# A third load buffer for fc1's weight dequantization, with its intermediate in PSUM

## The edit

The f32 intermediate of the dequantization moves from two SBUF buffers (`B_dqf`) to three PSUM banks that are idle in this stage (`P[4]`, `P[5]`, `PS`). The SBUF that this frees holds a third buffer for the integers and a third for the scales, and there is a third semaphore. Units go round three buffers in place of two: unit `k` waits for the copy and the subtraction of unit `k - 3`, and its load is issued after the copy instruction of unit `k - 3`. The order of the instructions on every engine stays as it was.

```diff
-    B_dqq = [sb(f"B_dqq{i}", 184320 + i * 2048, [128, 512], I32) for i in range(2)]
-    B_dqs = [sb(f"B_dqs{i}", 188416 + i * 2048, [128, 512], F32) for i in range(2)]
-    B_dqf = [sb(f"B_dqf{i}", 192512 + i * 2048, [128, 512], F32) for i in range(2)]
+    B_dqq = [sb(f"B_dqq{i}", [184320, 186368, 192512][i], [128, 512], I32) for i in range(3)]
+    B_dqs = [sb(f"B_dqs{i}", [188416, 190464, 194560][i], [128, 512], F32) for i in range(3)]
...
-    ldq = [Sem(nc, es, f"ldq{i}") for i in range(2)]
+    ldq = [Sem(nc, es, f"ldq{i}") for i in range(3)]
...
+        PD1 = [P[4], P[5], PS]
...
-            if k < 2:
+            if k < 3:
...
-                vector.wait_ge(ldq[k % 2].h, dq_ld[k])
-                if k >= 2:
-                    vector.wait_ge(ac.h, ac_cp1[k - 2])
-                    vector.wait_ge(ve.h, ve_dq[k - 2])
-                i = vector.scalar_tensor_tensor(B_dqf[k % 2][:], B_dqq[k % 2][:], -128.0,
-                                                B_dqs[k % 2][:], ALU.add, ALU.mult)
+                vector.wait_ge(ldq[k % 3].h, dq_ld[k])
+                if k >= 3:
+                    vector.wait_ge(ac.h, ac_cp1[k - 3])
+                    vector.wait_ge(ve.h, ve_dq[k - 3])
+                i = vector.scalar_tensor_tensor(PD1[k % 3][:, 0:512], B_dqq[k % 3][:], -128.0,
+                                                B_dqs[k % 3][:], ALU.add, ALU.mult)
...
-                i = scalar.activation(A_w1h[:, dst], B_dqf[k % 2][:], AF.Copy)
+                i = scalar.activation(A_w1h[:, dst], PD1[k % 3][:, 0:512], AF.Copy)
                 ac.inc(i)
                 ac_cp1[k] = ac.n
-                if k + 2 < 8 * ND:
-                    fb2, g2 = (k + 2) // ND, (k + 2) % ND
-                    rd(scalar, ldq[k % 2], B_dqq[k % 2][:],
+                if k + 3 < 8 * ND:
+                    fb2, g2 = (k + 3) // ND, (k + 3) % ND
+                    rd(scalar, ldq[k % 3], B_dqq[k % 3][:],
                        q1_h[g2 * 128:(g2 + 1) * 128, fb2 * 512:(fb2 + 1) * 512])
-                    dq_ld[k + 2] = rd(scalar, ldq[k % 2], B_dqs[k % 2][:],
+                    dq_ld[k + 3] = rd(scalar, ldq[k % 3], B_dqs[k % 3][:],
                                       s1_h[g2, :, fb2 * 512:(fb2 + 1) * 512])
...
-                i = vector.tensor_tensor(C_w1l[:, dst], B_dqf[k % 2][:], A_w1h[:, dst],
+                i = vector.tensor_tensor(C_w1l[:, dst], PD1[k % 3][:, 0:512], A_w1h[:, dst],
                                          ALU.subtract)
```

More of the change, by code:

```diff
@@ L1085, in _ @@
                         sync.wait_ge(shh[1].h, shh_total[1])
-                    rd(sync, ldq[k % 2], B_dqq[k % 2][:],
+                    rd(sync, ldq[k % 3], B_dqq[k % 3][:],
                        q1_h[g * 128:(g + 1) * 128, fb * 512:(fb + 1) * 512])
-                    dq_ld[k] = rd(sync, ldq[k % 2], B_dqs[k % 2][:],
+                    dq_ld[k] = rd(sync, ldq[k % 3], B_dqs[k % 3][:],
                                   s1_h[g, :, fb * 512:(fb + 1) * 512])
```

## What the kernel has to compute

```python
def _dequant(q, scales, g):
    K, N = q.shape
    w = (q.astype(jnp.float32) - 128.0).reshape(K // g, g, N) * scales[:, None, :]
    return w.reshape(K, N)
...
h = (x - mu) * jax.lax.rsqrt(var + EPS) * ln_gamma + ln_beta
hf = h.reshape(-1, H)                    # H = 1024
w1 = _dequant(fc1_q, fc1_scales, G)      # 1024 x 4096, G = 128
y = hf @ w1 + fc1_bias
y = jax.nn.silu(y)
w2 = _dequant(fc2_q, fc2_scales, G)      # 4096 x 1024
z = y @ w2 + fc2_bias
return residual + 0.5 * z.reshape(residual.shape)
```

## The kernel as it stood

| what | before |
|---|---|
| measured time, median of 2 runs | 2949.88 us (2925.69 and 2974.06) |
| the profiled execution: its own time | 2936.8 us |
| the profiled execution: span of the slowest core (core 6) | 2935.2 us |
| spans of the eight cores | 2905.8 to 2935.2 us |
| busy share: TensorE, ScalarE, VectorE, GpSimd | 79%, 26%, 23%, 9% |
| dequantization of fc1's weights on VectorE, first to last instruction | 1258.6 to 1557.9 us |
| TensorE busy in 1410 to 1450, in 1450 to 1490, in 1650 to 1850 us | 26.8 of 40, 16.5 of 40, 195.3 of 200 us |
| mean granted TensorE clock in the same three stretches | 0.83, 0.70, 1.00 of full speed |

### Profiler output for the unedited kernel

How to read it: one execution, slowest core, us unless ns; L and a number is a source line. 1 busy time by engine, 2 the same in 40 slices (tenths; PEclk the granted TensorE clock), 3 DMA queues, 4 the chain that set the end, 5 groups by cost and what they waited for, 6 DMA issues and landing times.

```text
span 2935.2 us, 26723 instructions; the slowest of 8 cores (2905.8 to 2935.2 us)
## 1 busy us (share of the span) xinstructions
PE 2323.4 (79%) x10296; PEld 1042.3 (36%) x10500; DVE 683.6 (23%) x910; ACT 756.0 (26%) x882; POOL 277.3 (9%) x547
## 2 busy tenths in 40 slices
PE   0359999996788878425667999999644899999998
PEld 0124444443333433212223444444311344444443
DVE  4422321114433232332221000000044312221222
ACT  3211321112323322145554343333244100000000
POOL 1000000000000000001222333333300000000000
PEclk9879999998888877667888999999855899999999
DMA  7534622213211111184343213222355422223330
GB/s 238 150 75 86 155 58 46 43 28 115 87 65 58 37 36 36 48 167 143 118 120 87 50 44 87 58 58 58 105 208 202 129 86 87 86 86 101 101 101 15
DMA packets 364558, 268.25 MB, mean 91 GB/s; under 512 B 181216, under 2 KB 312304, under 8 KB 364048
## 3 DMA queue, kind: packets, MB, share of 16 engines
q1 hardware_dynamic: 229728, 136.36, 17.8%
q10 hardware_dynamic: 131520, 108.02, 12.5%
q0 software_dynamic: 3184, 22.14, 2.3%
HBM read 157.41 MB, written 75.50 MB: 79 GB/s over the span
## 4 chain that ended last, share of the span: by engine, by line
PE 68%; DMA 8%; ACT 8%; DVE 6%; issue 4%; ACTq 3%; POOL 1%; SPq 1%; DVEq 0%; POOLq 0%
PE P L350 39%; PE P L1364 21%; PE P L861 7%; DMA B_dqs<-s 3%; ACTq L205 3%; DMA B_dq2s<-s 3%; DMA hxn<-B_sl 2%; ACT L1156 1%; SPq L200 1%; ACT B_yf L1156 1%; ACT L804 1%; ACT L1110 1%; ACT L1312 1%; PE PTp L837 1%; DVE B_dq2f L1303 1%
## 5 line engine op out<-in xcount | busy, mean ns | idle before, releaser
L350 PE MATMUL P<-B_hth,A_w1h 128*128 128x512 bf16 x1003 | 386.6, 385 | 133.8 <-ACT B_yf L1156 132.5
L1364 PE MATMUL P<-A_w2h,B_ygh 128*128 128x512 bf16 x1004 | 393.8, 392 | 109.0 <-DVE C_w2l L1320 107.8
L350 PE MATMUL P<-B_htl,A_w1h 128*128 128x512 bf16 x1004 | 386.9, 385 | 56.7 <-DVE C_w1l L1127 54.3
L1364 PE MATMUL P<-C_w2l,B_ygh 128*128 128x512 bf16 x1003 | 394.3, 393 | 5.3 <-DVE C_w2l L1320 4.3
L1364 PE MATMUL P<-A_w2h,B_ygl 128*128 128x512 bf16 x1004 | 395.2, 394 | 1.4 <-issue 0.4
L350 PE MATMUL P<-B_hth,C_w1l 128*128 128x512 bf16 x1003 | 386.2, 385 | 1.2 <-issue 0.2
L350 PE MATMUL P<-B_xth,C_wh 128*128 128x512 bf16 x502 | 193.1, 385 | 161.3 <-DMA B_xtl<-hxn 94.0
L1156 ACT ACT_TABLE_LOAD x128 | 164.2, 1283 | 396.1 <-PE P L350 306.7
L350 PEld LDWEIGHTS P<-B_hth,A_w1h 128*128 128x128 bf16 x1024 | 101.6, 99 | 319.0 <-issue 203.6
L1364 PEld LDWEIGHTS P<-A_w2h,B_ygh 128*128 128x128 bf16 x1024 | 101.9, 100 | 260.0 <-issue 146.6
L350 PE MATMUL P<-B_xtl,C_wh 128*128 128x512 bf16 x502 | 193.0, 384 | 0.7 <-issue 0.2
(11 more groups left out here) (144 smaller groups left out, 2592.4 us busy)
## 6 DMA issues: line engine op xcount, KB each, us to landing
hy<-B_yst ACTq DMA_DIRECT2D x64, 512.0 KB, 6.2
B_ygh<-hy SPq DMA_DIRECT2D x32, 512.0 KB, 4.1
B_ygl<-hy SPq DMA_DIRECT2D x32, 512.0 KB, 5.3
B_dq2q<-q SPq DMA_DIRECT2D x32, 512.0 KB, 3.8
B_dq2s<-s SPq DMA_DIRECT2D x32, 512.0 KB, 4.6
B_dqq<-q ACTq DMA_DIRECT2D x62, 256.0 KB, 3.2
B_dqs<-s ACTq DMA_DIRECT2D x62, 256.0 KB, 4.3
A_x<-x POOLq DMA_DIRECT2D x16, 512.0 KB, 27.6
```

Of the source, the lines that this page charges most:

```text
L350: i = tensor.matmul(psum_ap, lhsT[a][lslc(g)], rhsT[b][rslc(g)], start=(n == 0), stop=(n == 23))
L1364: i = tensor.matmul(P[pb + h2][:, 0:512], (B_ygh, B_ygl)[a][:, fc * 256 + jj * 128:fc * 256 + (jj + 1) * 128], (A_w2h, C_w2l)[c][:, fc * D ...
```

## Expected

The prediction took TensorE in fc1's first pass to be bound by ScalarE's copies and evictions; 28 us (seven blocks), 3 us (first block) and 2 us (clock), about 33 us off 2936.8 us, gave 2904 us, range 2875 to 2935 us.

## On the chip

New time over old: 0.9886, so faster.

| what | before | after |
|---|---|---|
| measured time, first timing (medians, all runs) | 2956.79 us | 2938.04 us |
| ratio, first timing | | 0.9886 (0.9847 to 0.9925) |
| ratio, second timing, in another session | | 0.9925 (0.9896 to 0.9955) |
| the profiled execution: its own time / span of its slowest core | 2936.8 / 2935.2 us | 2901.1 / 2899.4 us |

The medians hold executions in which the cores of a die ran at a lower clock, up to 3340 us before and 3310 us after; the ratios (with 95% intervals) leave those out.

The account below looks back on a forecast made before the run.

Parts of the forecast that it names:

- The cause: In fc1's weight dequantization, two load buffers are too few: mostly this stretches each copy block by 4 to 6 us.
- PSUM in place of SBUF leaves durations about as they are: In fc1's dequantization, moving the intermediate to PSUM should leave the instructions' durations about unchanged; no gain was counted for it.
- 28 us from seven copy blocks at 4 us each: In ScalarE's copy blocks after the first, 4 us of the 4 to 6 us excess comes back in each of seven.
- Not all of it, because the loads would need 270 GB/s: Copy blocks keep some excess: 512 KB per 1.9 us needs 270 GB/s, while the first block moved 195 GB/s.
- 3 us in the first block: The first copy block, limited by bandwidth more than by buffers, gives 3 us of its 30.
- 2 us from TensorE's clock: Shorter waits may keep TensorE's clock a little higher, worth 2 us.
- The sum: All terms together take about 33 us off the profiled execution's 2936.8 us, giving 2904 us.
- Nothing given back: The later passes, bound by TensorE itself, neither give the gain back nor add to it.
- The way to the other side, that three loads in flight only land later each: Shared bandwidth and slower PSUM copies keep blocks at 19 to 21 us: 2937 us, or 2945 with transposing loads delayed.

## Looking back

### Why the prediction was right

fc1's weight is made in 64 units, eight to a block. A unit takes two loads of 256 KB, VectorE's dequantization to f32 and ScalarE's copy to bf16; after each block ScalarE does the Silu evictions that free TensorE's two PSUM banks, and before blocks 3, 5 and 7 it also issues four stores of 512 KB.

- **The cause: right.** The claim was that two load buffers were too few. In the kernel before, VectorE's dequantization of fc1's weight waited for its loads. The prediction counted 90.5 us of such waits, of which 22.3 us is the very first wait, which no further buffer shortens, and 68 us lie inside the stage; the change left 33 us. These waits stretched ScalarE's blocks of eight copies, and the blocks held back the Silu evictions that free TensorE's two PSUM banks. With the third load buffer alone, and the f32 intermediate left in SBUF, the kernel took 0.9921 and 0.9931 of the time before in two timings; the whole change, measured beside the second, took 0.9925. The third load buffer is the main cause of the gain: the stretch from the first to the last of the 64 copies fell from 294.2 us to 272.6 us with it alone, to 271.3 us with the whole change.
- **PSUM in place of SBUF leaves durations about as they are: right, it adds next to nothing.** With the intermediate in PSUM and two load buffers the ratio was 1.0009 (0.9973 to 1.0045). A copy that reads PSUM took 597 ns against 629 ns, which is 2 us over 64 copies; the whole change and the one with its intermediate left in SBUF, timed side by side, differed by 1.7 us from first to last copy. The third buffer of the intermediate plays no part either: two did as well.
- **28 us from seven copy blocks at 4 us each: the mechanism right, the size off.** The seven blocks gave 20.6 us (145.4 to 124.8 us), 2.9 us each, and 17.3 us in a second profile of the change. The excess over the 15.3 us of ScalarE's own work had been read from two blocks of one core, 4 and 6 us. Over all cores it was 3.2 us in the blocks that follow no store, and these came down by 2.8 us, to within half a microsecond of ScalarE's own work. It was 7.8 us in the blocks behind stores, and only 3.1 us of that came back. One mean of 4 us stood for two kinds of block.
- **"Not all of it, because the loads would need 270 GB/s": wrong for half of the blocks.** The step took 195 GB/s, read in a stretch with transposing loads, for what the loads can reach. Without stores beside them the loads kept up: a block of 15.3 us had no wait for data, with 235 GB/s moved and the DMA engines 77% busy. Its first loads are issued before it starts, so it never asks for 270 GB/s throughout. Where stores of 2 MB went out just before, bytes and depth both count. With a fourth load buffer these blocks fell from 20.0 to 16.9 us, as one more load goes ahead of the stores. With three load buffers and the stores issued by SyncE they stayed long, at 21.2 us, and a load beside the stores landed in 11 us.
- **3 us in the first block: right.** It went from 27.4 to 23.9 us.
- **2 us from TensorE's clock: not there.** The mean granted clock from first to last copy did rise, from 0.75 to 0.77 of full speed, but no time came of it. fc1 from first to last weight load shrank by 18.9 us, no more than the blocks after the first gave less the 1.2 us by which the gaps grew. After the last copy the pass took 545.6 us against 545.1 us.
- **The sum: 33 us forecast, 33 us in the first timing (0.9886), but 22.9 us by the stage's own times** (20.6 + 3.5 - 1.2, in place of 28 + 3 + 2). The first pair of profiles differs by 29.5 us in its mean span; 6.6 us of it arose before the first copy, which the change does not speed up, and was gone in a second profile of the change (first copy at 1247.6 us, against 1247.7 us before it). The second timing, 0.9925, is 22 us, and its profile has 274.1 us from first to last copy, 20.1 us less than before. So the size of the effect is 20 to 23 us, and the match of the first timing with the forecast is luck: the term of the seven blocks was too large by 7 us, the clock's by 2 us.
- **Nothing given back: right.** fc2, from its first weight load to the end of the span, took 799.2 us in both profiles.
- **The way to the other side, that three loads in flight only land later each:** in the middle of the stage the second load of a pair landed in 4.7 us (4.2 us before). That is half a microsecond for a full unit of head start, so it cost little. fc1's transposing loads were delayed too: the last of them landed 3 to 8 us after the second block of copies began, and 4 to 6 us before it in the kernel before. TensorE has no wait for them in either profile, as they fetch the next chunk of tokens.

The page "DMA: Bandwidth & Descriptors" of the Trainium skill, under "Rules for kernel authors", says to issue a DMA early and to wait for it late, so that its fixed cost overlaps. The trace agrees: issued one unit earlier, a load took 4.7 us in place of 4.2 us, and VectorE waited 33 us in place of 68 us. How much of a load's time is fixed cost no run here shows.

The page "ScalarE: Activation LUTs" of the Trainium skill, under "What ACT_TABLE_LOAD costs", gives about 1283 ns for a table load, and the 64 loads ahead of the copies show just that. It also says, under "Table sets: the hidden batching unit", that only a switch between sets needs one, with copy a member of every set. This trace differs: each copy has its own load, also where eight copies follow one another, which makes 10.3 us of a block's 15.3 us, or 82 us over the 64 copies by this trace. No run here tells why, or whether the kernel could do without them.

### What to carry to other kernels

Where a loop waits for loads while its buffers go round, ask how long the engine's own work of the loop is, and give the loads buffers until that work alone is the length; then stop, for the rest lies elsewhere. Read the excess over that length for each kind of iteration apart: here those without stores had 3.2 us to give and gave 2.8 us, and those behind stores had 7.8 us and gave only 3.1 us. Look also at what the earlier loads push back: here the transposing loads slid towards the second block, and with a fourth buffer into it. Before a gain of 1% is put down to a change, compare also the stretches that the change does not touch: here they differed by 6.6 us between two profiles.

### What was not expected of the hardware

- The DMA engines moved more than was thought possible: 237 GB/s as the mean of 40 us with transposing loads among them, 99% busy, and 235 GB/s at 77% busy over a block without them.
- A copy of 128x512 f32 to bf16 on ScalarE took 597 ns when it read PSUM and 629 ns when it read SBUF, in every profile. VectorE's two operations, of which one writes and one reads the intermediate, stayed at about 0.7 us each (dequantization 701 to 696 ns, subtraction 693 to 690 ns, on the slowest cores).
- Adding buffers is not monotone by block: the fourth took 3.1 us from each block behind stores and added 6.0 us to block 1, into which the transposing loads had slid.
